# Rounded products first, rest parts waited for later, and twelve identity matmuls behind the warm-up, in a gated cross-attention and LoRA-FFN kernel

## The diff under test

The helper `three` is gone. Each unit now runs all its hi-with-hi products first and waits for a rest part just ahead of the products that read it. `DATA_LATE` waits for the rest of the data last, `WEIGHTS_LATE` for the rest of the weights last. The number of products is unchanged. `apply` waits for a new semaphore `exp_hi`, which ScalarE's first `Exp` signals. Six units `fill`, of two fp32 identity matmuls each into `o_ps[1]`, are put in TensorE's list: five ahead of `xT 0.0` and one behind it. In the list of SyncE only line breaks differ.

```diff
 TENSOR_ORDER = (
-    "xT 0.0, k 0.0, q 0.0, v 0.0, k 0.1, scores 0.0, v 0.1, q 0.1, scores 0.1, v 0.2, q 0.2, k 0.2, apply 0.0, "
+    "fill 0.0, fill 0.1, fill 0.2, fill 0.3, fill 0.4, xT 0.0, fill 0.5, k 0.0, q 0.0, v 0.0, k 0.1, scores 0.0, "
...
+        def wait_rounded(eng, name, pieces=None):
+            for i in range(WEIGHTS[name]) if pieces is None else pieces:
+                eng.wait_ge(rounded[name][i], 1)
...
-                    act.activation(probs[0][:, k % 2, :, :, :], c, ACT.Exp, scale=SCALE)
+                    act.activation(probs[0][:, k % 2, :, :, :], c, ACT.Exp, scale=SCALE).then_inc(exp_hi, 1)
                     act.activation(c, c, ACT.Exp, scale=SCALE).then_inc(exp_done, 1)
...
-            def three(out_, lhs, rhs, cut_l, cut_r, start, stop):
-                pe.matmul(out_, cut_l(lhs[0]), cut_r(rhs[0]), start=start, stop=False)
-                pe.matmul(out_, cut_l(lhs[0]), cut_r(rhs[1]), start=False, stop=False)
-                return pe.matmul(out_, cut_l(lhs[1]), cut_r(rhs[0]), start=False, stop=stop)
+            HI, LO = 0, 1
+            WEIGHTS_LATE = [(HI, HI), (HI, LO), (LO, HI)]
+            DATA_LATE = [(HI, HI), (LO, HI), (HI, LO)]
...
+                if what == "fill":
+                    for _ in range(2):
+                        pe.matmul(o_ps[1][:, 0, 0:128], ident[:, :], ident[:, :], start=True, stop=True)
+                    continue
...
                 elif what == "apply":
-                    if (b, k) in VECTOR_PROBS:
-                        pe.wait_ge(probs_lo, VECTOR_PROBS.index((b, k)) + 1)
-                    wait(pe, probs2_lo, b, k)
+                    wait(pe, exp_hi, b, k)
                     wait(pe, o_normed, b, k - 2)
-                    wait(pe, v_lo, b, 1 + 2 * (k // (NP // 2)))
+                    wait(pe, v_hi, b, 1 + 2 * (k // (NP // 2)))
...
-                    for h in range(2):
-                        for j in range(JC):
-                            last = three(o_ps[k % 2][:, h, :], v, probs,
-                                         lambda w: w[:, j, k, h:h + 2, :].rearrange("k a d -> k (a d)"),
-                                         lambda w: w[:, k % 2, h, j, :], j == 0, j == JC - 1)
+                    for n, (vp, pp) in enumerate(DATA_LATE):
+                        if vp == LO:
+                            wait(pe, v_lo, b, 1 + 2 * (k // (NP // 2)))
+                        if pp == LO:
+                            if (b, k) in VECTOR_PROBS:
+                                pe.wait_ge(probs_lo, VECTOR_PROBS.index((b, k)) + 1)
+                            wait(pe, probs2_lo, b, k)
+                        for h in range(2):
+                            for j in range(JC):
+                                last = pe.matmul(o_ps[k % 2][:, h, :],
+                                                 v[vp][:, j, k, h:h + 2, :].rearrange("k a d -> k (a d)"),
+                                                 probs[pp][:, k % 2, h, j, :], start=n == h == j == 0,
+                                                 stop=n == 2 and h == 1 and j == JC - 1)
                 elif what == "q":
-                    wait(pe, xT_lo, b)
+                    wait(pe, xT_hi, b)
                     if b == 0:
-                        wait_split(pe, "wq", [k])
+                        wait_rounded(pe, "wq", [k])
+                    for n, (wp, xp) in enumerate(DATA_LATE if b or k == 0 else WEIGHTS_LATE):
+                        if xp == LO:
+                            wait(pe, xT_lo, b)
+                        if wp == LO and b == 0:
+                            wait_split(pe, "wq", [k])
...
                 elif what == "wo":
                     wait_split(pe, "wo")
+                    for n, parts in enumerate([[(HI, HI), (HI, LO)], [(LO, HI)]]):
+                        for c in range(NP):
+                            if c % 2 == 0:
+                                wait(pe, o_lo if n else o_hi, b, c // 2)
...
                 elif what == "gateT":
-                    wait(pe, x2T_lo, b)
+                    wait(pe, x2T_hi, b)
```

More of the change, by code:

```diff
@@ L224, in gated_cross_attention_and_lora_ffn @@
         ctx_hi = event("ctx_hi", 1)
+        exp_hi = event("exp_hi", NP)
         exp_done = event("exp_done", NP)
@@ L612, in _ @@
                 ps = bank(what, b, k) if (what, b, k) in bank_of else None
+                if what == "fill":
+                    assert TENSOR.index((what, b, k)) < TENSOR.index(("apply", 0, 1))
+                    for _ in range(2):
+                        pe.matmul(o_ps[1][:, 0, 0:128], ident[:, :], ident[:, :], start=True, stop=True)
+                    continue
                 if what != "apply":
@@ L615, in _ @@
                 if what == "scores":
-                    wait(pe, q_lo, b, k // 2)
-                    wait(pe, k_lo, b, k // 2)
+                    wait(pe, q_hi, b, k // 2)
+                    wait(pe, k_hi, b, k // 2)
                     slot, a = k // 2 % 2, k % 2
-                    for j in range(JC):
-                        keys = slice(128 * j, 128 * j + 128)
-                        for n, (kp, qp) in enumerate([(0, 0), (0, 1), (1, 0)]):
+                    for n, (kp, qp) in enumerate([(HI, HI), (HI, LO), (LO, HI)]):
+                        if qp == LO:
+                            wait(pe, q_lo, b, k // 2)
+                        if kp == LO:
+                            wait(pe, k_lo, b, k // 2)
+                        for j in range(JC):
+                            keys = slice(128 * j, 128 * j + 128)
                             for h, rows in enumerate(HEAD_ROWS):
@@ new lines, in _ @@
+                    for n, (wp, xp) in enumerate(DATA_LATE if b or k == 0 else WEIGHTS_LATE):
[3 more added lines that the diff above has]
+                            wait_split(pe, "wq", [k])
+                        for a in range(2):
+                            cols = slice(128 * (2 * k + a), 128 * (2 * k + a) + 128)
+                            for c in range(KC):
+                                last = pe.matmul(ps[:, T * a:T * a + T], wq[wp][:, c, cols], xT[xp][:, c, :],
+                                                 start=n == a == c == 0, stop=n == 2 and a == 1 and c == KC - 1)
@@ L653, in _ @@
                     last.then_inc(q_mm, 1)
                 elif what == "k":
-                    wait(pe, ctx_lo, b)
+                    wait(pe, ctx_hi, b)
                     if b == 0:
[L657 to L662, removed]
+                        wait_rounded(pe, "wk", [k])
@@ new lines, in _ @@
+                    for n, (wp, xp) in enumerate(DATA_LATE if b else WEIGHTS_LATE):
+                        if xp == LO:
+                            wait(pe, ctx_lo, b)
+                        if wp == LO and b == 0:
+                            wait_split(pe, "wk", [k])
+                        for a in range(2):
+                            cols = slice(128 * (2 * k + a), 128 * (2 * k + a) + 128)
+                            for c in range(KC):
+                                last = pe.matmul(ps[:, M * a:M * a + M], wk[wp][:, c, cols], cT[xp][:, c, :],
+                                                 start=n == a == c == 0, stop=n == 2 and a == 1 and c == KC - 1)
@@ L665, in _ @@
                     half, j = divmod(k, 2)
-                    wait(pe, ctx_lo, b)
+                    wait(pe, ctx_hi, b)
                     if b == 0:
[L668 to L671, removed]
+                        wait_rounded(pe, "wv", [half])
+                    for n, (wp, xp) in enumerate(DATA_LATE if b else WEIGHTS_LATE):
+                        if xp == LO:
+                            wait(pe, ctx_lo, b)
+                        if wp == LO and b == 0:
+                            wait_split(pe, "wv", [half])
+                        for c in range(KC):
+                            last = pe.matmul(ps[:, :], cT[xp][:, c, 128 * j:128 * j + 128],
+                                             wv[wp][:, c, HALF * half:HALF * half + HALF],
+                                             start=n == c == 0, stop=n == 2 and c == KC - 1)
                     last.then_inc(v_mm, 1)
@@ L677, in _ @@
                     wait_split(pe, "wo")
[L678 to L683, removed]
+                    for n, parts in enumerate([[(HI, HI), (HI, LO)], [(LO, HI)]]):
+                        for c in range(NP):
+                            if c % 2 == 0:
+                                wait(pe, o_lo if n else o_hi, b, c // 2)
+                            for op, wp in parts:
+                                last = pe.matmul(ps[:, 0:D], oT[op][:, c, 128 * k:128 * k + 128], wo[wp][:, c, :],
+                                                 start=n == c == wp == 0, stop=n == 1 and c == NP - 1)
                     last.then_inc(wo_mm, 1)
@@ L688, in _ @@
                 elif what == "gateT":
-                    wait(pe, x2T_lo, b)
+                    wait(pe, x2T_hi, b)
                     wait_split(pe, "gate", [0])
```

(30 more changed lines are left out.)

## The computation

```python
# x, ctx: (16, 256, 256); 16 heads of 64; F = 1024; E = 8 experts of rank 4
def attention(x, ctx, mask):
    q, k, v = heads(x @ Wq), heads(ctx @ Wk), heads(ctx @ Wv)
    sim = einsum('bhid,bhjd->bhij', q, k) * 64 ** -0.5
    sim = clip(where(mask[:, None, None, :], sim, -big), -5.0, 5.0)
    return merge(softmax(sim) @ v) @ Wo + bo

def ffn(x):
    top1 = argmax(x @ gate_W.T + gate_b, axis=-1)
    base = x @ wi_W.T + wi_b
    # for each token only the expert top1 counts
    inter = relu(base + (x @ lora_A[top1].T) @ lora_B[top1].T)
    return inter @ wo_W.T + wo_b

x = x + tanh(g_xattn) * attention(layernorm(x), ctx, mask)
x = x + tanh(g_ffn) * ffn(layernorm(x))
```

## The kernel as it stood

| what | value |
|---|---|
| median of 3 runs | 141.48 us (140.96 to 141.66) |
| profiled execution, its own time | 141.3 us |
| its span on the slowest core (core 1) | 139.5 us |
| spans of the eight cores | 136.5 to 139.5 us |
| mean granted TensorE clock of the cores | 0.975 to 1.0 (core 1: 0.976) |
| TensorE busy | 124.8 us, 89%, 990 matmul records |
| VectorE busy | 100.7 us, 72% |
| ScalarE busy | 85.0 us, 61% |
| GpSimd busy | 76.2 us, 55% |
| shares of the chain that ended last | PE 57%, POOL 12%, DVE 10%, DMA 7%, ACT 6%, issue 6% |

### One profiled run, no edit

The page is one execution under the profiler, slowest core; times in us unless marked ns, Lnnn a source line. Parts: engine busy times, 40 slices in busy tenths (PEclk is TensorE's granted clock), DMA queues, the critical chain, the costliest instruction groups (busy, mean ns, idle before and its releaser), DMA issues.

```text
span 139.5 us, 2637 instructions; the slowest of 8 cores (136.5 to 139.5 us)
## 1 busy us (share of the span) xinstructions
PE 124.8 (89%) x990; PEld 114.8 (82%) x990; DVE 100.7 (72%) x210; ACT 85.0 (61%) x135; POOL 76.2 (55%) x64
## 2 busy tenths in 40 slices
PE   5834998999999998999999999696959999989992
PEld 5834986798899997989999998495949998979991
DVE  0542499976899999898899998987798467341711
ACT  3137285949978999988966975769693510111600
POOL 3413455564399676899849885967982301300000
PEclk9995599999999999999999999999999999999999
DMA  4769992152900000000005200000000000110011
GB/s 136 177 202 359 337 278 108 33 193 19 362 2 0 2 0 5 0 0 0 5 9 219 75 5 0 0 0 5 2 0 0 0 5 0 38 38 0 5 38 38
DMA packets 4332, 9.39 MB, mean 67 GB/s; under 512 B 608, under 2 KB 1120, under 8 KB 4320
## 3 DMA queue, kind: packets, MB, share of 16 engines
q1 hardware_dynamic: 4320, 9.22, 20.6%
HBM read 8.70 MB, written 0.52 MB: 66 GB/s over the span
## 4 chain that ended last, share of the span: by engine, by line
PE 57%; POOL 12%; DVE 10%; DMA 7%; ACT 6%; issue 6%; SPq 1%; ACTq 0%; DVEq 0%; POOLq 0%
PE g_ps L594 10%; PE g_ps L596 9%; PE g_ps L595 9%; DMA w_buf<-in_Wq 7%; PE s_ps L625 6%; POOL probs_lo_part L483 5%; PE o_ps L594 5%; PE o_ps L595 4%; PE o_ps L596 4%; PE s_ps L594 3%; PE s_ps L596 3%; PE s_ps L595 3%; DVE exp_s L852 2%; POOL oT_lo L464 2%; POOL wi_lo L458 2%
## 5 line engine op out<-in xcount | busy, mean ns | idle before, releaser
L483 POOL TENSOR_TENSOR probs_lo_part<-exp_s,probs_hi_part 128x1024 fp32r<-128x1024 f32 (+1 forms) x16 | 37.7, 2361 | 14.0 <-ACT exp_s L523 14.0
L594 PE MATMUL o_ps<-probs_hi_part,v_hi 128*128 128x256 f32 x64 | 19.2, 300 | 3.2 <-POOL probs_lo_part L483 2.5
L852 DVE SCALAR_TENSOR_TENSOR exp_s<-s_ps,bound 128x1024 f32<-128x1024 f32 x16 | 19.5, 1221 | 3.1 <-PE s_ps L625 1.6
L522 ACT ACTIVATE probs_hi_part<-exp_s 128x1024 fp32r<-128x1024 f32 x16 | 16.9, 1056 | 2.6 <-DVE exp_s L852 2.5
L595 PE MATMUL o_ps<-probs_lo_part,v_hi 128*128 128x256 f32 x64 | 18.1, 282 | 0.0
L596 PE MATMUL o_ps<-probs_hi_part,v_lo 128*128 128x256 f32 x64 | 18.0, 282 | 0.0
L523 ACT ACTIVATE exp_s<-exp_s 128x1024 f32<-128x1024 f32 x16 | 16.7, 1046 | 0.0
L594 PEld LDWEIGHTS o_ps<-probs_hi_part,v_hi 128*128 128x128 f32 x64 | 12.1, 189 | 4.9 <-POOL probs_lo_part L483 3.1
L464 POOL TENSOR_TENSOR oT_lo<-o_raw,oT_hi 128x512 fp32r<-128x512 f32 x8 | 10.4, 1302 | 6.5 <-ACT oT_hi L507 6.5
L595 PEld LDWEIGHTS o_ps<-probs_lo_part,v_hi 128*128 128x128 f32 x64 | 12.2, 190 | 0.0
L596 PEld LDWEIGHTS o_ps<-probs_hi_part,v_lo 128*128 128x128 f32 x64 | 12.2, 190 | 0.0
(11 more groups left out here) (174 smaller groups left out, 408.4 us busy)
## 6 DMA issues: line engine op xcount, KB each, us to landing
w_buf<-in_Wk SPq DMA_DIRECT2D x4, 256.0 KB, 9.0
w_buf<-in_Wv SPq DMA_DIRECT2D x2, 512.0 KB, 8.8
w_buf<-in_Wq SPq DMA_DIRECT2D x4, 256.0 KB, 9.2
w_buf<-in_Wo SPq DMA_DIRECT2D x2, 512.0 KB, 10.0
w_buf<-in_woT SPq DMA_DIRECT2D x2, 512.0 KB, 4.3
w_buf<-in_wiT SPq DMA_DIRECT2D x2, 512.0 KB, 3.9
x_in<-in_x SPq DMA_DIRECT2D x3, 256.0 KB, 2.9
c_in<-in_ctxT SPq DMA_DIRECT2D x2, 256.0 KB, 3.2
```

The costliest lines, as they stand in the source:

```text
L483: pool.tensor_tensor(lo, exp_s[:, k % 2, heads, :, :], as_f32(hi), ALU.subtract) \
L522: act.activation(probs[0][:, k % 2, :, :, :], c, ACT.Exp, scale=SCALE)
L594: pe.matmul(out_, cut_l(lhs[0]), cut_r(rhs[0]), start=start, stop=False)
L852: last = dve.scalar_tensor_tensor(exp_s[:, k % 2, :, :, :].rearrange("p h j t -> p (h j) t"), s_ps[k % 2][:, :, :, :].rearrange("p h j t - ...
```

## A guess before measuring

The prediction took TensorE to bound the kernel, busy 124.8 of 139.5 us. It summed 1.3 us at the start and 2.0 us of 2.9 between 84 and 104 us to 3.3, forecasting 138.2 us, range 136.6 to 140.4.

## On the chip

Change in run time: -2.8%.

The changed kernel takes 137.46 us (median of 4 runs, 136.78 to 138.00) against 141.33 us before: a ratio of 0.972, 95% interval 0.967 to 0.978. Timed again on another chip, where the kernel before takes 139.94 us, it takes 136.83 us, a ratio of 0.978 (0.974 to 0.981).

A forecast was written before the change was run, and what follows sets the result against it.

The forecast's parts named there:

- the sum: Whole kernel: 1.3 us spared at the start plus 2.0 between 84 and 104 us, 3.3 us in all, giving 138.2 us.
- the case for a slower kernel: VectorE (20 to 29 us) and GpSimd's late chain hold units, added waits cost TensorE 10 ns each: 142.3 us, chance 0.05.

## Review

### Why the prediction was right in its time and wrong in two of its steps

The main cause is apply. Its eight products of rounded probabilities now run while GpSimd still subtracts the rest; of the 3.1 us that the whole change spares (139.94 to 136.83 us on one chip), the kernel with apply alone recast spares 2.1 (137.88 us), and the changed kernel with only apply's waits put back loses 2.3 (139.13 us). TensorE around apply 1.6 and apply 1.7 in the kernel before, core 1:

```profile
102.09 0.39 PE L594 MATMUL o_ps<-probs_hi_part,v_hi 128*128 128x256 f32 x1 [1.07 <-POOL probs_lo_part L483]
...
103.50 0.28 PE L596 MATMUL o_ps<-probs_hi_part,v_lo 128*128 128x256 f32 x1
104.47 0.36 PE L594 MATMUL o_ps<-probs_hi_part,v_hi 128*128 128x256 f32 x1 [0.69 <-issue]
```

GpSimd on the same core, subtracting for apply 1.7:

```profile
102.59 1.79 POOL L483 TENSOR_TENSOR probs_lo_part<-exp_s,probs_hi_part 128x512 fp32r<-128x512 f32 x1 [0.56 <-ACT exp_s L523]
```

The same in the changed kernel, core 2:

```profile
97.76 0.63 PE L660 MATMUL o_ps<-probs_hi_part,v_hi 128*128 128x256 f32 x4
98.23 0.64 PE L660 MATMUL o_ps<-probs_hi_part,v_lo 128*128 128x256 f32 x4
99.97 0.75 PE L660 MATMUL o_ps<-probs_lo_part,v_hi 128*128 128x256 f32 x4 [1.10 <-POOL probs_lo_part L488]
100.55 0.64 PE L660 MATMUL o_ps<-probs_hi_part,v_hi 128*128 128x256 f32 x4
```

Before, TensorE waits 1.07 us and then has twelve matmuls to run, 1.4 us, before apply 1.7 can follow, after another 0.69 us. The profile names no releaser for that last wait, but it ends 0.09 us behind GpSimd's half of the next rest (102.59 and 1.79, so 104.38): it is a fourth wait of the same kind. In the changed kernel TensorE waits 1.10 us with eight of the twelve done, and the next unit starts 0.58 us after the rest has come. The wait is not shorter; what stands behind it is.

Point by point:

- That eight of apply's twelve matmuls run before the rest is there and hide about 2.3 us of three waits between 84 and 104 us, with 2.0 us of 2.9 counted for the whole middle: right in mechanism. From the start of wq_hi 0.0 (the rounding of the first piece of Wq) to the start of GpSimd's last rstd, on cores at full clock, the time falls by 1.8 us with apply alone recast (103.94 to 102.16 us) and rises by 2.0 us when only its waits are put back (101.66 to 103.63). Two details were off: the first of the three waits (0.48 us) ends at 54.68 us, outside that stretch, where about half of apply's gain already stands, and the fourth wait of 0.69 us was not counted.
- That the four hi-with-hi products of q 0.0 run in its wait for wq_lo and spare 0.9 us: wrong. With the clock at full speed qT_hi, the copy of q 0.0 out of PSUM, starts 3.59 us behind wq_hi against 3.80 before, 0.2 us. q 0.0 writes the bank that xT 0.0 was transposed into, and that bank is free only when VectorE has subtracted xT_lo out of it. So the unit waits for xT_lo all the same, whatever it reads first. With xT 0.0 in another bank q 0.0 started while that subtraction still ran, and qT_hi came 3.30 us behind wq_hi. The Trainium skill, "PSUM — Partial Sum Buffer", section "PSUM bank collisions raise a hardware error", tells authors to guard PSUM by bank and not by address, which is what this kernel's bank waits do: in the trace q 0.0 started 0.06 us after the subtraction's end.
- That the wait of `gateT 0.0` for x2T_lo, 1.3 us, shrinks by about 0.6: wrong, it is 1.3 us before and after. By the code gateT 0.0 takes the bank of x2T 0.0, which is free only behind x2T_lo, so the cause is likely the same as at q 0.0; another bank for it was not tried.
- That the fills keep the clock up and so spare 0.9 us on the other eight matmuls of q 0.0, counted at half: right in mechanism, too small on the slowest core. Before, core 1 ran q 0.0 with matmuls 0.21 us apart at a granted clock of 0.50, and on it and on cores 2, 4 and 6 qT_hi came 5.0 us behind wq_hi, against 3.8 on the others; in the changed kernel 15 of 16 profiled cores have 3.6. The changed kernel took 137.91 us without its fills and 136.83 with them, 1.1 us, but by the ratios only 0.6 (0.982 and 0.978), and their intervals overlap. It is a gain of single cores: where the clock had been up anyway the fills alone changed nothing (103.94 and 103.88 us from wq_hi to rstd), and added alone they took the kernel to 139.49 us from 139.90, which is not told from no change. Nor do they reach every core: two of the first four runs of the changed kernel had one core at a mean clock of 0.987 and took 137.70 and 138.00 us, the other two had none below 0.998 and took 137.22 and 136.78 us. The Trainium skill, "TensorE: Matmul & The Clock Gate", section "Part 1: The HAM clock gate", has TensorE at 1.2 GHz by default when idle and at 2.4 GHz once busy; the spacings of 0.21 and 0.12 us agree.
- Not in the sum: wo, the output projection. Its second-sequence units now start on the rounded oT_hi and wait for oT_lo last. From the last oT_lo to the last rstd the changed kernel takes 6.60 us against 7.07, 0.47 us less; with apply alone recast it takes 7.04, with all but apply's waits 6.92, so most of this gain needs both.
- That waits already satisfied are nearly free: nothing contradicts it, and no run shows the 10 ns each that the case for a slower kernel put on them. From 29 to 84 us TensorE ran 485 matmul records in 55.00 busy us, 0.113 each, against 473 in 54.52, 0.115 each, before.

The sum was 3.3 us; the measured gains are 3.9 us on the first chip and 3.1 on the second. That it came out so near is in part luck: most of the 0.9 us at q 0.0 and the gain at x2T_lo never came, and were made up by the fills' full size and by wo. The case for a slower kernel, 142.3 us, was that VectorE and GpSimd's late chain hold the units where they are. It fell because GpSimd's chain did move: it waits on ScalarE, which waits on TensorE. Nor does a gain at the start get lost on the way: in the kernel before, the four cores whose qT_hi came 1.25 us later than on the others were still 0.8 to 1.3 us late at the last rstd.

### What to carry to other kernels

Splitting a unit's wait pays when the products of what is ready are long enough to fill the wait for the rest, and when the output is free: look up who last held the output's PSUM bank before counting on an early start. A wait that stays as long but has less work standing behind it is still a gain, so compare the start of the next unit and not the wait. On eight cores a fix of the clock counts only when the slowest core gets it.

### What the runs showed of the hardware

The granted clock of the windows can stand at 1.00 where TensorE plainly runs at half speed. Core 6 of the kernel before:

```profile
10.00:13.00 3.00, 2.31 (x11) 2.02 (x10) 0.61 (x2) 2.70 (x5) 1.05 (x1) 1.00 0.98 307
13.00:16.50 3.50, 3.13 (x14) 3.07 (x15) 1.90 (x3) 0.70 (x2) 2.09 (x2) 1.00 1.02 312
```

Its matmuls of 256 columns start 0.21 us apart there (13.93, 14.14, 14.36 us), as on core 1 at a granted 0.50, and the mean of the core reads 1.000. In the first microseconds the spacing of equal matmuls is the safer sign.

Two subtractions of 512 columns that overlap on VectorE and GpSimd do not share time evenly: VectorE's took 1.74 us beside GpSimd's 1.29, and 0.68 us in the run where it came first and GpSimd's took 1.60. The Trainium skill, "SBUF — State Buffer", section "Terms", says that these two engines hold a shared port for a whole instruction while the other blocks; these numbers agree, as VectorE's ended 0.54 us behind GpSimd's and GpSimd's 1.16 us behind VectorE's. Which of the two starts first was decided by 0.09 us in one run and 0.24 us in the other; what that is worth in the kernel's time was not measured by itself.
